# Two cross attention stages: two-sequence stacks, rows moved within SBUF, maxima rows on ScalarE's queue

**Profiler page.** One profiled execution on the slowest core, in us unless ns is written; L12 is line 12 of the kernel. 1 busy time (PEld: TensorE's weight loads), 2 busy tenths in 40 slices (PEclk: granted clock), 3 DMA queues, 4 the chain that ended last, 5 costly groups with the idle time before them and its releaser, 6 DMA issues. The chain is left out here.

```text
span 1474.7 us, 21573 instructions
## 1 busy us (share of the span) xinstructions
PE 1105.3 (75%) x6674; PEld 811.7 (55%) x6674; DVE 1053.1 (71%) x2685; ACT 636.2 (43%) x1477; POOL 636.5 (43%) x748
## 2 busy tenths in 40 slices
PE   3762479999999599999437857331788848799997
PEld 3551356777776467888333525320344436588886
DVE  3557546666666689999867853693677558999987
ACT  1334646666664243444134523111355625344543
POOL 1110026677667576666430016360000047566664
PEclk9886679999999789999778979565799968899999
DMA  4250000000000011111063200018222011101012
GB/s 140 63 196 0 0 29 1 2 1 2 1 1 1 1 36 50 50 44 50 8 207 110 70 1 1 29 55 214 64 61 58 5 57 51 29 31 56 29 36 65
DMA packets 63018, 70.29 MB, mean 48 GB/s; under 512 B 8330, under 2 KB 45203, under 8 KB 62044
## 3 DMA queue, kind: packets, MB, share of 16 engines
q1 hardware_dynamic: 62924, 69.14, 15.5%
HBM read 54.47 MB, written 15.43 MB: 47 GB/s over the span
## 5 line engine op out<-in xcount | busy, mean ns | idle before, releaser
L1126 POOL CAST e_h_high<-e_h 128x512 fp32r<-128x512 f32 x288 | 255.9, 919 | 154.2 <-ACT e_h L1301 151.3
L1192 DVE TENSOR_TENSOR e_h_low<-e_h,e_h_high 128x512 fp32r<-128x512 f32 x288 | 253.1, 935 | 21.9 <-POOL e_h_high L1126 14.3
L1806 ACT ACTIVATE L_prob<-bank 128x512 f32<-128x512 f32 x192 | 112.6, 602 | 129.3 <-PE bank L1846 128.0
L1301 ACT ACTIVATE e_h<-bank,w_L_b 128x512 f32<-128x512 f32 x160 | 108.6, 691 | 116.4 <-PE bank L1325 116.3
L1775 DVE TENSOR_REDUCE L_nmax<-bank 128x2 f32<-128x512 f32 x192 | 123.1, 683 | 28.4 <-PE bank L1836 27.2
L910 ACT ACTIVATE ca_prob<-ca_sm,ca_mx 128x128 f32<-128x128 f32 (+1 forms) x256 | 113.6, 448 | 58.1 <-DVE ca_mx L838 58.0
L1836 PE MATMUL bank<-L_ks,L_qs 128*128 128x256 bf16 x384 | 81.3, 299 | 60.8 <-DMA L_ks<-L_stack 51.4
L782 POOL TENSOR_SCALAR ca_prob<-ca_prob,ca_rden 128x128 f32<-128x128 f32 x128 | 78.2, 611 | 105.3 <-DVE ca_rden L848 105.3
L1301 ACT ACTIVATE e_h<-bank 128x512 f32<-128x512 f32 x128 | 76.2, 600 | 99.7 <-PE bank L1325 92.5
L783 POOL TENSOR_SCALAR ca_prob<-ca_prob,ca_rden 128x256 f32<-128x256 f32 x128 | 119.1, 930 | 0.0
L1323 PE MATMUL bank<-e_x_high,e_first_high 128*128 128x512 f32 x288 | 115.9, 402 | 1.9 <-ACT e_h L1301 1.9
(11 more groups left out here) (348 smaller groups left out, 2458.9 us busy)
## 6 DMA issues: line engine op xcount, KB each, us to landing
e_gate_row<-e_gate_rows SPq DMA_DIRECT2D x64, 256.0 KB, 3.1
L_stack<-L_parts SPq DMA_DIRECT2D x48, 256.0 KB, 3.4
e_raw<-in_L_W SPq DMA_DIRECT2D x20, 256.0 KB, 3.6
L_qs<-L_stack SPq DMA_DIRECT2D x8, 432.0 KB
L_ks<-L_stack SPq DMA_DIRECT2D x8, 432.0 KB
L_qs<-L_stack SPq DMA_DIRECT2D x8, 396.0 KB
L_ks<-L_stack SPq DMA_DIRECT2D x8, 396.0 KB
e_raw<-in_L_up_w SPq DMA_DIRECT2D x8, 256.0 KB, 5.9
```

What stands on the lines that cost most here:

```text
L1126: nc.gpsimd.tensor_copy(h_high[n % 2][:, c, :], h[n % 2][:, c, :]).then_inc(high_r, 1)
L1192: nc.vector.tensor_tensor(h_low[n % 2][:, c, :], h[n % 2][:, c, :], as_f32(h_high[n % 2][:, c, :]), ALU.subtract).then_inc(low_r, 1)
L1301: nc.scalar.activation(h[n % 2][:, c, :], k.bank[UPS[(4 * n + c) % NU]][:], act_fn, bias=w["L3_b1"][:, u:u + 1] if bias else 0.0).then_inc ...
L1806: nc.scalar.activation(flat(prob[h % NP][:]), k.bank[BE[h % 2]][:], ACT.Exp, scale=SCALE).then_inc(ex_r, 1)
```

**Starting point.**

| what | value |
|---|---|
| median of three runs | 1477.36 us (1475.37 to 1479.51) |
| profiled execution: time / span in the trace | 1476.48 / 1474.7 us |
| mean granted TensorE clock | 0.875 of full speed |
| busy: PE / DVE / ACT / POOL | 75% / 71% / 43% / 43% |
| TensorE idle ahead of the score matmuls (L1836) until a stack landed | 103.1 us in 4 waits |
| the same, until VectorE had reduced an earlier head | 40.9 us in 99 waits |

**Reference program.**

```python
# q_in: [8, 256, 128] (layer 3: layer-normed x), ctx: [8, 256, 128]
q, k, v = q_in @ Wq + bq, ctx @ Wk + bk, ctx @ Wv + bv      # per sequence
s = einsum("bqhd,bkhd->bhqk", heads(q), heads(k)) / sqrt(D)  # D = 128 / H
s = s + mask                                                 # layer 3 only
p = softmax(s, axis=-1)
stream = stream + merge(einsum("bhqk,bkhd->bqhd", p, heads(v))) @ Wo + bo
```

**Patch.** Both stages become one block each, with all loops written out. A stack now holds two sequences, interleaved by head (ring of 3 in layer 2, of 2 in layer 3), and is filled by DMAs that go from the parts in SBUF to the stack's partitions in SBUF, in runs of 1 KB, with no DRAM between. Only the first two sequences are prepared ahead of the heads; the others are projected and split within the head loop, two of the splits' steps by GpSimd, by the tables below. The stacks are cleared by ScalarE, those of the first heads in the stages before, and no longer by GpSimd. The maxima rows go in one DMA per tile half, from SBUF to SBUF, issued by ScalarE. Scores rotate through three banks; the value products have one. The bias is added by GpSimd per sequence, the float copy of the mask is gone, and its row form lies on 4 partitions instead of 8. Expert weights of the next stage are issued in slots 1 to 4.

```diff
+def clear(k, act, tag, side, ring):
+    dst = k.stack[tag][side][ring][k.cleared_from[tag]:P, :].bitcast(F32)
+    k.nc.scalar.copy(dst, k.w["zero"][k.cleared_from[tag]:P, 0:1].to_broadcast(list(dst.shape))).then_inc(k.cleared[tag], 1)
...
-    BS, BE, BV, B_MAX, B_OUT = (2, 3), (5, 6), (7, 0), 1, 4
+    BS, BE, BV, B_OUT, B_MISC = (0, 1, 2), (3, 4), 5, 6, 7
+    if H > 8:
+        PREPARED = {0: {2: (1, 3), 3: (5, 7)}, 1: {4: (5, 8)}, 2: {5: (5, 8)}, 3: {6: (5, 8)}, 4: {7: (5, 8)}}
+        STACKED = {1: 1, 3: 2, 5: 3}
+    else:
+        PREPARED = {0: {2: (0, 1), 3: (2, 3)}, 1: {4: (2, 3), 5: (4, 6)}, 2: {6: (3, 6)}, 3: {7: (3, 6)}}
+        STACKED = {1: 1, 2: 2, 4: 3}
...
+        def write_rows(eng, m, side, n):
+            r = m % RING
+            for j in range(6):
+                if SLOTS[side][j] == n:
+                    dst = (qs, ks)[side][r][j * D:(j + 1) * D, :]
+                    eng.dma_start(dst.rearrange("d (h c) -> d h c", c=2 * L), parts[m % 2][:, n, side, :, :].rearrange("p b t -> p (b t)")).then_inc(stacked[r], 16)
...
+                def own_rows(m):
+                    r = m % RING
+                    if m >= RING:
+                        sp.wait_ge(e_ps, 2 * (m - RING + 1) * H)
...
-                        sp.dma_start(mx.rearrange("b (c q) -> (b c) q", q=P), nT[half][ring][:]).then_inc(nwrote[ring], 16)
-                        sp.wait_ge(nwrote[ring], (b // RING * 2 + half + 1) * 16)
-                        sp.dma_start(qs[ring][R:R + 3, half * HB * L:(half + 1) * HB * L], mx.rearrange("b (r c) -> (b r) c", r=3)).then_inc(nrow[half][ring], 16)
...
+                def split(b):
+                    p, at = parts[b // 2 % 2], b % 2
+                    pool.wait_ge(part_r[0], b + 1)
+                    pool.wait_ge(qk_r, 2 * b + 2)
+                    nc.gpsimd.tensor_tensor(pair(rest[at]), pair(qk[at]), p[:, 0, :, b % 2, :], ALU.subtract).then_inc(rest_r, 1)
+                    pool.wait_ge(part_r[1], b + 1)
+                    nc.gpsimd.tensor_tensor(p[:, 2, :, b % 2, :], pair(rest[at]), p[:, 1, :, b % 2, :], ALU.subtract).then_inc(part_r[2], 1)
...
+                def maxima(b, half):
+                    m, c = b // 2, b % 2
+                    act.wait_ge(nt_r, b * 2 + half + 1)
+                    rows = qs[m % RING][R:R + 3, :].rearrange("r (h c t q) -> r h c t q", h=H, c=2, t=T2)
+                    for t in range(T2):
+                        act.dma_start(rows[:, half * HB:(half + 1) * HB, c, t, :], nT[half][c][t:6 * HB:T2, :]).then_inc(nrow[half][c], 16)
...
+                        if h == 0:
+                            for b in PREPARED.get(s - 1, {}) if s >= 2 else ():
+                                middle(b)
+                        if h == H - 1:
+                            for b in PREPARED.get(s, {}):
+                                high(b)
+                                if s == 0:
+                                    middle(b)
```

More of the change, by code:

```diff
@@ L604, in stage_fourier @@
     TURNS = B // S
+    k.raw["e3"], k.raw_in["e3"] = [k.sb(f"e3_raw{j}", [P, 2, 512], F32, k.rest) for j in range(4)], k.sem("e3_raw")
+    stacks(k, "L3", 54, 16 * L, 2, k.attention3)
     with ExitStack() as local:
@@ L1409, in stage_self_attention @@
     k.y = k.sb("y_stream", [P, NT, P], F32, k.layer2)
+    stacks(k, "L2", 99, 8 * L, 3, k.layer2)
     groups = [slice(j * T, (j + 1) * T) for j in range(NT // T)]
@@ L1445, in _ @@
                 order.close()
+            @block.scalar
+            def _(act):
+                for at in range(6):
+                    clear(k, act, "L2", at % 2, at // 2)
             @block.tensor
@@ L1567, in bf16_parts, with stacks, stage_cross_attention @@
     return parts
-def stage_cross_attention(k, tag, H, stream, norm, masked):
-    nc, w = k.nc, k.w
-    D, S = P // H, 4
+def stacks(k, tag, rows, width, ring, memory):
+    k.stack[tag] = tuple([k.sb(f"{tag}_{n}{j}", [P, 2 * width], BF16, memory) for j in range(ring)] for n in ("qs", "ks"))
+    k.cleared[tag] = k.sem(f"{tag}_cleared")
+    k.cleared_from[tag] = 96 if rows > 96 else 0
+def clear(k, act, tag, side, ring):
+    dst = k.stack[tag][side][ring][k.cleared_from[tag]:P, :].bitcast(F32)
+    k.nc.scalar.copy(dst, k.w["zero"][k.cleared_from[tag]:P, 0:1].to_broadcast(list(dst.shape))).then_inc(k.cleared[tag], 1)
+def stage_cross_attention(k, tag, H, stream, norm, masked, cleared):
+    nc, w, T = k.nc, k.w, 4
+    D = P // H
     R, HL, HB, G = 6 * D, H * L, H // 2, H // 4
@@ L1723, in stage_cross_attention @@
[L1723 to L1728 removed]
+        all_v, val = sb("all_v", [P, NT, P])[0], sb("val", [P, T2, H, 32], c=2)
@@ new lines, in stage_cross_attention @@
+        xT, ctxT = sb("xT", [P, NT, P])[0], sb("ctxT", [P, B, L])[0]
+        xn = sb("xn", [P, NT, P])[0] if norm else stream
+        six, two, rstd = (sb(n, s)[0] for n, s in (("six", [P, NT, 6]), ("two", [P, NT, 2]), ("rstd", [P, NT])))
+        qk, rest, parts = sb("qk", [P, 2 * L], c=2), sb("rest", [P, 2 * L], c=2), sb("parts", [P, 3, 2, 2, L], BF16, 2)
+        if masked:
+            mrow, mfloat, mpart = sb("mrow", [B // 2, 2 * L], U8)[0], sb("mfloat", [B // 2, 2 * L])[0], sb("mpart", [B // 2, 3, 2 * L], BF16)[0]
@@ new lines, in stage_cross_attention @@
+        nmax, nrest, nparts = sb("nmax", [P, 2 * H], c=2), sb("nrest", [P, 2 * HB], c=2), sb("nparts", [P, NB, 2 * HB], BF16, 2)
+        nT = [sb(f"nT_{half}", [6 * HB, P], BF16, 2) for half in "ab"]
+        prob = sb("prob", [P, 2, L], c=NP)
+        out32, rden, o, oT = sb("out32", [P, G, L], c=2), sb("rden", [P, H])[0], sb("o", [P, T2, P])[0], sb("oT", [P, L])[0]
+        stats, rs, n0 = k.norms(2 if norm else 0)
+        ctx_in, mask_in, const_in = each("ctx_in", 2), sem("mask_in") if masked else None, each("const_in", RING)
@@ L1729, in stage_cross_attention @@
+        first_rest, first_low, mask_out = sem("first_rest"), sem("first_low"), sem("mask_out") if masked else None
+        stacked, nrow = each("stacked", RING), [each("nrow_a", 2), each("nrow_b", 2)]
+        xn_r, xT_ps, xT_r, proj_ps, qk_r = (sem(n) for n in ("xn", "xT_ps", "xT", "proj_ps", "qk"))
+        part_r, rest_r, biased, mask_r = each("part", 3), sem("rest"), sem("biased"), sem("mask") if masked else None
+        v_ps, v_r, val_r = sem("v_ps"), sem("v"), sem("val")
         s_ps, mx_r, np_r, nt_ps, nt_r, e_ps, ex_r, pv_ps, o_ev = (sem(n) for n in (
@@ new lines, in to_stack @@
+                def to_stack(m):
+                    own_rows(m)
+                    for n in range(3):
+                        for b in (2 * m, 2 * m + 1):
+                            low_is_here(sp, b) if n == 2 else sp.wait_ge(part_r[n], b + 1)
+                        write_rows(sp, m, 0, n)
+                        if m >= 1:
+                            write_rows(sp, m, 1, n)
+                if masked:
+                    sp.dma_start(mrow[:], k.d["mask_rows"].rearrange("(m b) t -> m (b t)", b=2)).then_inc(mask_in, 16)
@@ new lines, in _ @@
+                for j, part in enumerate((slice(0, 2), slice(2, B))):
+                    sp.dma_start(ctxT[:, part, :], k.d["ctxT"][part].rearrange("b d l -> d b l")).then_inc(ctx_in[j], 16)
+                for r in range(RING):
+                    if cleared >= 2 * r + 2:
+                        constants(r)
+                if masked:
+                    sp.wait_ge(mask_r, 1)
+                    sp.dma_start(mask_parts_in_dram, mpart[:]).then_inc(mask_out, 16)
+                    sp.wait_ge(mask_out, 16)
@@ L1911, in _ @@
+                to_stack(0)
+                for r in range(RING):
+                    if cleared < 2 * r + 2:
+                        constants(r)
+                for s in range(B + 1):
+                    if s in STACKED:
+                        to_stack(STACKED[s])
+                    if masked and 1 <= s <= len(k.raw["e3"]):
+                        load_expert(k, sp, "e3", s - 1)
             @block.gpsimd
             def _(pool):
-                pool_slot(pool, 0, 0)
-                pool_slot(pool, 0, 1)
@@ new lines, in _ @@
+                if norm:
+                    order = Order(k, pool, "pool")
+                    for j, t in enumerate(groups_of):
+                        pool.wait_ge(stats, n0 + j + 1)
+                        rstd_on_pool(k, order, two[:, t, 1], rstd[:, t], t.stop - t.start).then_inc(rs, 1)
+                    order.close()
+                for j, x in enumerate(val):
+                    nc.gpsimd.memset(x[:, :, :, 0:1], 1.0)
+                    nc.gpsimd.memset(x[:, :, :, 1:32], 0.0).then_inc(val_r, 1)
@@ new lines, in _ @@
+                for b in range(B):
+                    pool.wait_ge(v_r, b // 2 + 1)
+                    if b == 0:
+                        pool.wait_ge(val_r, 2)
+                    if b >= 2:
+                        pool.wait_ge(pv_ps, (b - 1) * G)
```

(251 more changed lines are left out.)

379 lines of the change are left out of this document (89 added, 290 removed).

**Predicted.** The prediction took the preparation ahead of the heads, with TensorE nearly idle, and then the head loop to bound the kernel where the change acts. Its sum was 1477 - 54 - 21 - 4 = 1398 us, between 1376 and 1424.

**After the run.** Change in run time: +0.61%.

The changed kernel takes 1486.91 us (median of 12 runs, 1482.05 to 1489.35), the kernel before 1477.88 us in the same comparison: a ratio of 1.0061, 95% interval 1.0046 to 1.0076. It is slower by about 9 us, where 79 us were to be gained. The profiled execution has a span of 1485.6 us.

What follows compares the result with a forecast made beforehand.

Steps and rivals of the forecast that it cites:

- 54 us fall away ahead of layer 3's heads: Layer 3's preparation, 78 us before, was to take 24 us without mask-row wait, six sequences' splits and the DRAM way.
- 21 us ahead of layer 2's: Layer 2's preparation ahead of the heads, 37 us before, was to take 16 us.
- the step that let a stack's 1.57 MB travel at the 279 GB/s of the old transfers: In the preparation, 12 DMAs of 128 KB were to take 5.6 us, and a few for latency.
- the strongest way to slower: 1 KB pieces far below the old rate, eight stacks each some 10.5 us late: 1482 us; slower had chance 0.02.
- Which work would fall away: Layer 3's preparation: the mask-row wait (10.75 us for three operations), six of eight sequences' splits, the way through DRAM.
- The last step: Head loops of both layers keep their work and gain 4 us.
- 14 us of gaps won: Head loops, both stages: a third score bank closes part of TensorE's gaps, about 14 us.
- 8 us of added work: Head loops: six sequences' projections and additions, four value additions and ScalarE's DMA issues come in, 8 us.
- 2 us of late stacks: Head loops: stacks arriving late at slots 2 and 4 cost 2 us.

**Why the prediction was wrong.**

The forecast was 1398 us, between 1376 and 1424, by three steps: 54 us fall away ahead of layer 3's heads, 21 us ahead of layer 2's, and the loops gain 4 us net. The kernel came out at 1486.91 us, 1.0061 times the 1477.88 us of before. The preparations gave 54 us in place of 75, and the loops lost 58 us in place of gaining 4. Between the profiled executions of the two kernels another 6.7 us lie ahead of the two stages, a part that varies from execution to execution.

The main cause of the outcome is the step that let a stack's 1.57 MB travel at the 279 GB/s of the old transfers, in 5.6 us: layer 2's first stack took some 14 us. The old transfers went to DRAM and from DRAM to some hundred partitions at once. The new ones put each part of a stack into 16 adjacent partitions (layer 2) or 8 (layer 3), and there they ran at about 120 and 70 GB/s. With nothing changed but the destination, every sixth partition in place of adjacent ones, the rates were about 245 and 145 GB/s and the kernel took 1441.17 us, 45.7 us less and 2.4% less than before the change.

The forecast named such a fall in the rate as the strongest way to slower, with 1482 us, and held it unlikely because the later stacks had about a sequence's time in the loop to land. That argument looked at the stacks alone. No matmul in either loop waited for a later stack; what came late was the small DMA of the maxima rows, which is on its way at the same time and which TensorE waits for in every sequence: 28.0 us in layer 3's loop in three waits of up to 11.2 us. With the later sequences' rows not moved, these waits were gone and layer 3's loop took 156.0 us in place of 189.4. Whether the small DMA is held up in the DMA engines or on its way into the partitions was not tested. That 1482 us lies close to the measured time is luck: it was eight stacks at 10.5 us each, while the loss came from two first stacks, the maxima rows and, in layer 2, the work in the loop.

Ahead of the heads the forecast was 24 us for layer 3 and 16 us for layer 2; measured were 37.2 and 24.3, and with the rows spread 27.9 and 17.4. Which work would fall away was right: the three mask operations went from 10.75 to 1.11 us. The terms were out by 13 and 8 us, mostly by the rate of the moves.

The last step, that the head loop keeps its work and gains 4 us (14 us of gaps won, less 8 us of added work and 2 us of late stacks), failed in layer 2 for a second reason. There the loop went from 87.4 to 119.6 us and with the later rows not moved was still 110.2. Of the 14 us of gaps, the waits for VectorE's reductions, which the third score bank was to hide, had made up only 7.6 us over both loops; how much more was won no run shows. The 8 us of added work were too few, and the place of the work in an engine's queue was left out. ScalarE's copies for the splits stand in front of the exponentials and wait for GpSimd; made by GpSimd alone, on top of the spread rows, they let that loop fall from 110.6 to 102.2 us. Of the 14.8 us that are then left over the kernel before, 9.7 lie in the first third of the loop, where TensorE has 12.2 us of projections that used to lie ahead of the heads; that they cause it is argued, not shown. With the maxima rows issued by SyncE and not by ScalarE, an undisturbed sequence took 9.45 us in place of 10.21, but there later stacks came late and the whole took 1449.53 us. In layer 3 the gain was right in kind: without the later moves its loop was 7.4 us shorter than before.

**What to carry to other kernels.**

Ask where a transfer lands before pricing it: here a rate read from transfers to many partitions or to DRAM did not hold for transfers into a few adjacent partitions. Where the order of the contraction rows is ours to choose, spreading the same rows over distant partitions can cost nothing. Before bulk transfers move into a loop, look for the small DMA on the loop's path that is under way at the same time, since here that was what came late. Price work moved into a loop by what stands behind it in its engine's queue, and not by its duration alone.

**What the runs showed of the hardware.**

- Moves within SBUF to 16 adjacent partitions ran at about 120 GB/s with the DMA engines nine tenths busy, to 8 adjacent partitions at about 70 GB/s (half of the time at 46 to 61); to the same number of partitions at a distance of six, at about 245 and 145 GB/s.
- A DMA of 6 KB, 0.7 us to issue, was waited for by TensorE for up to 11.2 us while 1.57 MB of such moves and expert weights were under way on another queue, and for 7.64 us beside such moves alone. The 256 KB loads of expert weights issued behind the moves landed after 13.1 us (median of four), against 5.7 us with the rows spread.
- Three VectorE operations on 8x256 elements took 10.75 us while GpSimd cleared stacks; three on 4x512, with the clearing on ScalarE, took 1.11 us.
